# Moving the residual additions of the ssm and ff layers from VectorE to GpSimd, with a new order of steps

## The chip, the cores and the metric

The kernel runs on one core of a Trainium2 chip. The metric is the device time of one execution in microseconds (us). Five engines work side by side, each with its own queue of instructions: TensorE (PE; its weight loads are listed as PEld), VectorE (DVE), ScalarE (ACT), GpSimd (POOL) and SyncE (SP). SP does nothing here but start transfers (DMA), and ACT starts some as well. Semaphores tie the engines together.

## The reference, cut to what matters

Two layers run over x with B=2, N=1024 tokens and C=256 features. All of it is fp32, and layernorm here has no weights of its own.

```python
# layer 0: attention and MLP, modulated by a condition vector per batch element
ada = silu(c @ ada1_w + ada1_b) @ ada2_w + ada2_b           # six vectors per batch
x = x + gate_msa * modulate(layernorm(attention(x)), shift_msa, scale_msa)    # 16 heads
x = x + gate_mlp * modulate(layernorm(gelu(x @ fc1 + b) @ fc2 + b), shift_mlp, scale_mlp)
# layer 1
emb = silu(t) @ ada_w + ada_b                               # six vectors again
norm = layernorm(x) * (1 + scale_msa) + shift_msa
x = x + gate_msa * (gelu(norm @ ssm_w1 + b) @ ssm_w2 + b)              # 256 -> 256 -> 256
norm2 = layernorm(x) * (1 + scale_mlp) + shift_mlp
x = x + gate_mlp * (gelu_tanh(norm2 @ ff_w1 + b) @ ff_w2 + b)          # 256 -> 512 -> 256
```

The two additions to x in layer 1 are the residuals that the change is about.

## The kernel before

**Tiling.** The 2 x 1024 tokens are four chunks of 512 (two per batch element), and each chunk has two halves of 256 tokens. The four attention groups of four heads in a chunk are units. x lies in SBUF as fp32 in `x_all`, 128 tokens of a tile on the partitions and 256 features in a row. An fp32 product is made of three matmuls, high by high, low by high and high by low part (`product`, L1005), so every left operand has to be split first: ScalarE writes the high part (`...hi`, `hh`), VectorE or GpSimd subtracts it to get the low part (`...lo`).

**What sets the order.** A table `ORDER` (L72 to L173) lists 1272 steps by name. Every engine walks the whole table and carries out the steps of its own kinds only, so that the table sets the order on each engine, on SP's queue and on ACT's DMA queue, each of them strictly in order. `numbered()` walks the same table to hand out PSUM banks (8), buffers for gelu results (2), for the split hidden values (3) and for q and k (`p_qk_buf`, 2 slots), and to number the semaphores. A step that needs a buffer waits for the step that gave it back.

**The steps, by name.** The last two numbers of a name are chunk and half.

- Front: `q`, `k`, `pq`, `pk` are products on PE; `qhi`, `khi`, `pqhi`, `pkhi` split them on ACT (L694, L645) and `qlo`, `klo`, `pqlo`, `pklo` on DVE (L861, L835). Groups 2 and 3 of the heads go through DRAM: SP stores them (`qst`, L495/L496, `kst`, L502/L503), and loads queries (`qa`, L510) and keys (`ka`, L479 and L485) back in another layout. Groups 0 and 1 need no such way. The slot of a `qst` is free when its store has landed. `s1` (L1127, PE) makes scores from which `max` (L876, DVE) takes the row maxima; `s2` and `exp` (L740, ACT) make the probabilities, `pv` (PE) the sums. `ld/adb`, `ld/xt0` and `ld/fc2` are loads of 1.5, 0.5 and 1 MB from ACT's queue.
- Layer 1, per chunk and half: `bn` (DVE, L794, L797) takes mean and variance; `rstd` (POOL, L607, L609) the reciprocal deviation; `z` (DVE, L983) normalises into `tz[h]`; `T2`, `T3` (PE, L1031) transpose it; `T3hi` (ACT) and `T3lo` (DVE, L851) modulate and split; `up` (PE) multiplies by the first matrix; `gelu` and `hh` (ACT, L762, L771); `lo` (POOL, L601) the low part; `dn` (PE) the second product; `y` (DVE, L989) multiplies by the gate, back into `tz[h]`; `res` (DVE, L997) adds `tz[h]` to `x_all`; `shift` (POOL, L619) adds a bias vector to `x_all`.
- After `res/ssm` the same half goes on with `bn/4`. After `res/ff` SP sends the half out (`out`), and `cen/1` of the next chunk may overwrite `tz[h]`, from which that chunk's `upd` and `T1` follow.

There are 16 `res` steps: ssm and ff, four chunks, two halves. One adds 128 partitions by 512 elements.

Of the kernel before, what the change touches and what calls it, by code (L numbers as in the profile page):

```python
# [20 lines left out]
T = CH // P  # L21
# [55 lines left out]
    s1/0/0/3 ada/0/1 pkhi/2 max/0/0/2/0 qst/1/1 max/0/0/2/1 v/0/0 max/0/0/3/0 pq/2 ld/adb max/0/0/3/1 qa/0/3 ld/xt0 in/adb vev/0/0 ld/fc2
    pklo/2 v/0/1 ka/0/1 pqhi/2 pq/3 pqlo/2 pkhi/3 vev/0/1 pklo/3 s1/0/1/0 pqhi/3 ada/0/2 ldxT/2 max/0/1/0/0 pqlo/3 split/ssm1 ld/ssm2
    mT/0/0 s1/0/1/1 ld/ff2 max/0/1/0/1 ada/0/3 ld/xt1 in/ssm2 max/0/1/1/0 mhi/0/0 split/ff1 mlo/0/0 s1/0/1/2 in/xt0 max/0/1/1/1 md/0/0
    s1/0/1/3 s1/0/2/0 max/0/1/2/0 ada/1/0 max/0/1/2/1 in/fc2 max/0/1/3/0 s1/0/2/1 xhi/2/0 ada/1/1 adaE/0 xhi/2/1 max/0/1/3/1 xlo/2/0 rT/0  # L80
    ada/1/2 rE/0 max/0/2/0/0 mod/0 xlo/2/1 max/0/2/0/1 mT/0/1 in/ff2 s1/0/2/2 mhi/0/1 max/0/2/1/0 s2/0/0/0/0 ada/1/3 mlo/0/1 max/0/2/1/1
    md/0/1 q/2/0 in/xt1 max/0/2/2/0 exp/0/0/0/0/0 split/fc2 vec/0 max/0/2/2/1 exp/0/0/0/0/1 adaE/1 s2/0/0/0/1 qhi/2/0 s1/0/2/3 s2/0/0/1/0
    exp/0/0/0/1/0 qlo/2/0 upb/0 exp/0/0/0/1/1 max/0/2/3/0 qst/2/0 s2/0/0/1/1 exp/0/0/1/0/0 max/0/2/3/1 s1/0/3/0 exp/0/0/1/0/1 pv/0/0/0
    max/0/3/0/0 exp/0/0/1/1/0 max/0/3/0/1 qa/1/0 exp/0/0/1/1/1 s1/0/3/1 s2/0/1/0/0 max/0/3/1/0 mT/0/2 exp/0/1/0/0/0 pv/0/0/1 max/0/3/1/1
    mhi/0/2 exp/0/1/0/0/1 mlo/0/2 s2/0/1/0/1 o/0/0 s1/0/3/2 md/0/2 s2/0/1/1/0 max/0/3/2/0 exp/0/1/0/1/0 upb/1 split/ssm2 ldx/3
    exp/0/1/0/1/1 max/0/3/2/1 oT/0/0 exp/0/1/1/0/0 s2/0/1/1/1 on/0/0 exp/0/1/1/0/1 s1/0/3/3 shift/1/1/1 pv/0/1/0 ldx/2 exp/0/1/1/1/0
    max/0/3/3/0 exp/0/1/1/1/1 max/0/3/3/1 s2/0/2/0/0 split/ff2 s1/1/0/0 exp/0/2/0/0/0 rT/1 mT/0/3 max/1/0/0/0 qa/1/1 pv/0/1/1 mhi/0/3
    exp/0/2/0/0/1 mlo/0/3 max/1/0/0/1 rE/1 s2/0/2/0/1 o/0/1 s1/1/0/1 md/0/3 s2/0/2/1/0 exp/0/2/0/1/0 max/1/0/1/0 upb/2 mod/1 exp/0/2/0/1/1
    max/1/0/1/1 s1/1/0/2 exp/0/2/1/0/0 shift/1/0/1 upbs pv/0/2/0 max/1/0/2/0 exp/0/2/1/0/1 max/1/0/2/1 shift/1/1/0 s1/1/0/3 s2/0/2/1/1
    max/1/0/3/0 s1/1/1/0 vec/1 exp/0/2/1/1/0 oT/0/1 qa/1/2 max/1/0/3/1 shift/1/0/0 exp/0/2/1/1/1 s2/0/3/0/0 on/0/1 exp/0/3/0/0/0 mT/1/0  # L90
    pv/0/2/1 exp/0/3/0/0/1 max/1/1/0/0 mhi/1/0 max/1/1/0/1 s2/0/3/0/1 o/0/2 s1/1/1/1 mlo/1/0 s1/1/1/2 exp/0/3/0/1/0 max/1/1/1/0 md/1/0
    oT/0/2 exp/0/3/0/1/1 s2/0/3/1/0 max/1/1/1/1 s2/0/3/1/1 exp/0/3/1/0/0 on/0/2 vec/2 pv/0/3/0 exp/0/3/1/0/1 qa/1/3 max/1/1/2/0
    exp/0/3/1/1/0 s1/1/1/3 max/1/1/2/1 exp/0/3/1/1/1 s1/1/2/0 max/1/1/3/0 s2/1/0/0/0 pv/0/3/1 exp/1/0/0/0/0 max/1/1/3/1 exp/1/0/0/0/1
    max/1/2/0/0 s2/1/0/0/1 o/0/3 s1/1/2/1 max/1/2/0/1 s2/1/0/1/0 exp/1/0/0/1/0 oT/0/3 max/1/2/1/0 exp/1/0/0/1/1 mT/1/1 q/2/1 on/0/3
    mhi/1/1 exp/1/0/1/0/0 mlo/1/1 exp/1/0/1/0/1 max/1/2/1/1 md/1/1 s1/1/2/2 shift/1/2/0 s2/1/0/1/1 qhi/2/1 s1/1/2/3 max/1/2/2/0 O/0/1
    exp/1/0/1/1/0 ldxT/3 qlo/2/1 O/0/0 shift/1/3/1 exp/1/0/1/1/1 max/1/2/2/1 Ohi/0/0 s1/1/3/0 pv/1/0/0 max/1/2/3/0 Ohi/0/1 shift/1/3/0
# [2414 lines left out]
```

## Time and profile before

| | us |
|---|---|
| median of 3 runs (lowest, highest) | 390.3 (388.61, 394.31) |
| the profiled execution: its own time | 392.82 |
| the profiled execution: its span, first to last instruction | 391.1 |
| busy: PE | 356.0 |
| busy: DVE | 246.9 |
| busy: ACT | 231.9 |
| busy: POOL | 177.1 |

Busy times are those of the profiled execution. They cover all stages together. Whether an engine holds the others up in a stage is read from windows of time and from the waits. Outside the span lie 392.82 - 391.1 = 1.7 us. A row of a timeline that reads "x2" stands for two instructions in a row; its bracket gives the idle time of the engine before it and what ended it.

### The profile page before, as it was taken

To read this page: it belongs to the slowest core of one execution; us is meant where nothing else is said; L and a number is where in the kernel's file an instruction comes from. 1 tells how busy PE (TensorE), PEld (TensorE's weight loads), DVE (VectorE), ACT (ScalarE), POOL (GpSimd) and SP (SyncE) were. 2 spreads that over 40 slices of the span, in tenths; PEclk is the share of its full clock that TensorE was granted. 3 is DMA by queue.
4 is the path that set the end of the run, shared out by engine and by line. 5 is a ranking of instruction groups with operands and counts; after the bars stand their busy time and mean duration, and the time that the engine had idled before them with its cause. 6 is when DMAs were issued, how large, how long until landed. Compare 5 with 4: busy or idle time off the path is not lost. (4 is left out here: it accounts for less than half of the span.)

```text
span 391.1 us, 7654 instructions
## 1 busy us (share of the span) xinstructions
PE 356.0 (91%) x2606; PEld 289.2 (74%) x2606; DVE 246.9 (63%) x565; ACT 231.9 (59%) x440; POOL 177.1 (45%) x185
## 2 busy tenths in 40 slices
...
PEclk9789655799999999999999999999999999997797
...
GB/s 231 239 238 302 307 206 136 132 155 174 158 166 101 2 83 42 105 2 58 42 1 42 4 42 3 26 3 28 3 0 2 1 29 29 0 2 0 0 30 34
DMA packets 20182, 30.90 MB, mean 79 GB/s; under 512 B 1933, under 2 KB 12807, under 8 KB 20136
## 3 DMA queue, kind: packets, MB, share of 16 engines
...
## 5 line engine op out<-in xcount | busy, mean ns | idle before, releaser
L601 POOL TENSOR_TENSOR p_hid<-p_gelu,p_hid 128x512 fp32r<-128x512 f32 x56 | 73.2, 1310 | 70.7 <-ACT p_hid L771 70.3
L876 DVE TENSOR_REDUCE p_nmax<-ps 128x2 f32<-128x512 f32 x128 | 82.4, 682 | 24.5 <-PE ps L1127 21.6
L740 ACT ACTIVATE p_probs<-ps 128x512 f32<-128x512 f32 x128 | 68.5, 602 | 17.2 <-PE ps L1139 15.4
L619 POOL TENSOR_TENSOR x_all<-x_all,p_vec 128x512 f32<-128x512 f32 x32 | 41.1, 1290 | 46.0 <-DMA p_vec<-pmod_dram 22.1
L1005 PE MATMUL ps<-p_fc_hi,p_hid 128*128 128x256 f32 x256 | 52.8, 289 | 0.7 <-POOL p_hid L601 0.7
L762 ACT ACTIVATE p_gelu<-ps,p_column 128x256 f32<-128x256 f32 x64 | 26.8, 469 | 28.9 <-PE ps L1005 27.7
L1005 PEld LDWEIGHTS ps<-p_fc_hi,p_hid 128*128 128x128 f32 x256 | 41.5, 188 | 3.2 <-POOL p_hid L601 1.2
L1005 PE MATMUL ps<-p_m_hi,p_fc_hi 128*128 128x256 f32 x128 | 36.8, 287 | 0.0
L762 ACT ACTIVATE p_gelu<-ps,p_upb_mod 128x256 f32<-128x256 f32 x48 | 20.1, 470 | 27.9 <-PE ps L1005 27.7
L771 ACT ACTIVATE p_hid<-p_gelu 128x512 fp32r<-128x512 f32 x56 | 35.2, 632 | 2.0 <-PE ps L1005 0.5
L1005 PE MATMUL ps<-p_fc_lo,p_hid 128*128 128x256 f32 x128 | 36.0, 281 | 0.0
L1005 PE MATMUL ps<-p_m_lo,p_fc_hi 128*128 128x256 f32 x128 | 35.8, 280 | 0.0
L1005 PE MATMUL ps<-p_m_hi,p_fc_lo 128*128 128x256 f32 x128 | 35.7, 279 | 0.0
L1151 PE MATMUL ps<-p_probs,p_v 128*32 128x512 f32 x256 | 34.9, 627 | 0.0
L1127 PE MATMUL ps<-p_ka,p_qa 49*128 49x256 f32 x256 | 30.7, 327 | 4.5 <-issue 3.2
L1127 PEld LDWEIGHTS ps<-p_ka,p_qa 49*128 49x128 f32 x256 | 22.6, 202 | 16.1 <-issue 10.9
L1139 PE MATMUL ps<-p_qa,p_ka 51*128 51x512 f32 x128 | 29.6, 475 | 0.0
L989 DVE TENSOR_TENSOR p_tz<-ps,p_vec 128x512 f32<-128x512 f32 x16 | 11.0, 688 | 27.2 <-PE ps L1005 27.0
L607 POOL TENSOR_TENSOR p_veps<-p_mv,p_eps 128x2 f32<-128x2 f32 x32 | 6.7, 209 | 47.3 <-DVE p_mv L797 47.2
L1005 PE MATMUL ps<-p_ff_hi,p_hid 128*128 128x256 f32 x128 | 26.0, 287 | 2.1 <-POOL p_hid L601 2.1
L1139 PEld LDWEIGHTS ps<-p_qa,p_ka 51*128 51x128 f32 x128 | 12.4, 194 | 17.6 <-issue 16.1
L1005 PEld LDWEIGHTS ps<-p_m_hi,p_fc_hi 128*128 128x128 f32 x128 | 24.1, 188 | 1.0 <-DVE p_m_lo L855 0.4
...
## 6 DMA issues: line engine op xcount, KB each, us to landing
...
```

The source lines that it names most:

```text
L601: pool.tensor_tensor(hid[:, TOOK[of][0], 1, :], gelu_out[:, TOOK[("gelu",) + step[1:]][0], :], hid[:, TOOK[of][0], 0, :].bitcast(F32), ALU ...
L607: pool.tensor_tensor(veps[:, at, :], mv[:, at, :, 1], (eps0 if L < 3 else eps1)[:, :], ALU.add).then_inc(s_eps, 1)
L619: pool.tensor_tensor(tiles(m, h), tiles(m, h), vec[:, m // NCH, SHIFT[L], :].rearrange("p (o c) -> p o c", o=1).broadcast_to([P, 2, C]), A ...
L740: act.activation(probs[:, kt, 2 * p + e, :], ps[:, TOOK["s2", a, g, kt, p][e], :], ACT.Exp, scale=SCALE).then_inc(s_exp, 1)
L762: done = act.activation(gelu_out[:, TOOK[step][0], i * HALF:(i + 1) * HALF], ps[:, bank, i * HALF:(i + 1) * HALF], ACT.Gelu_apprx_tanh if ...
L771: act.activation(hid[:, TOOK[step][0], 0, :], gelu_out[:, TOOK[("gelu",) + step[1:]][0], :], ACT.Identity).then_inc(s_h_hi, 1)
L876: dve.tensor_reduce(nmax[:, u % 2, e, 0, at:at + 2], ps[:, TOOK["s1", a, g, j][e], :].rearrange("p (t n) -> p t n", t=2), axis=AX.X, op=AL ...
L989: dve.tensor_tensor(tz[h][:, :, :], ps[:, TOOK["dn", what, m, h, 0][0], :].rearrange("p (t c) -> p t c", t=2), vec[:, m // NCH, GATE[what] ...
L1005: last = pe.matmul(dst, left[a][k], right[w][k], start=start and k == 0 and i == 0, stop=stop and k == n - 1 and i == 2, skip_group_check= ...
L1127: last = pe.matmul(banks[e][:, t * KEYS:(t + 1) * KEYS], qa[64 * e:64 * e + R_MAX, g, p, q0:q0 + P], ka[64 * e:64 * e + R_MAX, g * PAIRS + ...
L1139: last = pe.matmul(bank, ka[64 * e:64 * e + R_END, g * PAIRS + p, kt * P:(kt + 1) * P], qa[64 * e:64 * e + R_END, g, p, :], start=True, st ...
L1151: last = pe.matmul(dst[STRIP * h:STRIP * (h + 1), :], v_sb[:, b, kt, at:at + STRIP], probs[:, kt, h, :], start=kt == 0, stop=kt == KT - 1)
```

## The change

The `res` branch is taken out of VectorE's walk and put into GpSimd's, with the same two waits, the same operands and the same semaphore. The table `ORDER` is replaced by another arrangement of the same 1272 steps; no step is added or dropped. ACT's switches between function tables, counted along its order, go from 24 to 28.

```diff
@@ ORDER, second line of each (steps are moved all over the table, by up to 105 places)
-    xlo/1/0 qhi/0/1 masks pq/1 pqhi/0 whi/v wlo/v qlo/0/1 pk/0 in/proj pqlo/0 qst/0/1 q/1/0 silu biashl pqhi/1 pk/1 pkhi/0 ld/fc1 pqlo/1
+    xlo/1/0 pqhi/0 ada1 whi/v masks khi/0/1 wlo/v q/1/0 qhi/0/1 biashl pq/1 silu qlo/0/1 ld/proj pk/0 ld/fc1 in/proj klo/0/1 qst/0/1
...
@@ in gpsimd(pool), after the branch "lo"
+            elif kind == "res":
+                _, what, m, h = step
+                xt = x_all[:, m * T + 2 * h:m * T + 2 * h + 2, :]
+                pool.wait_ge(s_y, upto("y", what, m, h))
+                pool.wait_ge(s_shift, upto("shift", 3 if what == "ssm" else 4, m, h))
+                pool.tensor_tensor(xt, xt, tz[h][:, :, :], ALU.add).then_inc(s_res, 1)
@@ in vector(dve), after the branch "y"
-            elif kind == "res":
-                _, what, m, h = step
-                xt = x_all[:, m * T + 2 * h:m * T + 2 * h + 2, :]
-                dve.wait_ge(s_y, upto("y", what, m, h))
-                dve.wait_ge(s_shift, upto("shift", 3 if what == "ssm" else 4, m, h))
-                dve.tensor_tensor(xt, xt, tz[h][:, :, :], ALU.add).then_inc(s_res, 1)
```

In the changed file GpSimd's lines behind the new branch and ACT's lines stand six lower: `res` is L608, `rstd` L613 and L615, `shift` L625, and ACT's L694 is L700, L645 is L651.

**SP's queue in the front.** Before, two pairs of stores of q (`qst/1/0`, `qst/1/1`: L495, L496) stand ahead of the keys (`ka/0/1`: L479, L485), with the queries `qa/0/2` and `qa/0/3` (L510) and the store of k (L502, L503) between them:

```order
L495 DMA pq_dram<-p_qk_buf 128x2x512
L496 DMA pq_dram<-p_qk_buf 128x512
L510 DMA p_qa<-pq_dram 48x2x512 x2
L502 DMA pk_dram<-p_hid 128x2x256
L503 DMA pk_dram<-p_hid 128x256
L495 DMA pq_dram<-p_qk_buf 128x2x512
L496 DMA pq_dram<-p_qk_buf 128x512
L510 DMA p_qa<-pq_dram 48x2x512 x2
L479 DMA p_ka<-p_mask_neg 1x4x256 x2
L485 DMA p_ka<-pk_dram 48x4x256 x2
```

Now, the same stretch:

```order
L502 DMA pk_dram<-p_hid 128x2x256
L503 DMA pk_dram<-p_hid 128x256
L495 DMA pq_dram<-p_qk_buf 128x2x512
L496 DMA pq_dram<-p_qk_buf 128x512
L510 DMA p_qa<-pq_dram 48x2x512 x2
L479 DMA p_ka<-p_mask_neg 1x4x256 x2
L485 DMA p_ka<-pk_dram 48x4x256 x2
L510 DMA p_qa<-pq_dram 48x2x512 x2
L495 DMA pq_dram<-p_qk_buf 128x2x512
L496 DMA pq_dram<-p_qk_buf 128x512
```

The store of k moved ahead of `qst/1/0`, the keys ahead of `qa/0/3`, and the store `qst/1/1` from before the keys to the end of the stretch.

**ACT in the same stretch.** Before, `qhi/1/1` (L694 into `p_qk_buf`) and `pkhi/2` (L645, 128x256) stand ahead of the three loads (L462, L709, L462), and `pqhi/2` behind them:

```order
L694 ACTIVATE p_hid<-ps 128x256
L694 ACTIVATE p_qk_buf<-ps 128x512
L645 ACTIVATE p_qk_buf<-ps,p_one_rows,p_low_sign 128x256
L462 DMA p_adb_raw<-in_L_cond_ada_w 128x2x1536
L709 DMA x_all<-in_x 128x4x256
L462 DMA x_all<-in_L_cond_fc_w 128x8x256
L645 ACTIVATE p_qk_buf<-ps,p_one_rows,p_low_sign 128x512
```

Now:

```order
L700 ACTIVATE p_qk_buf<-ps 128x512
L651 ACTIVATE p_qk_buf<-ps,p_one_rows,p_low_sign 128x512
L651 ACTIVATE p_qk_buf<-ps,p_one_rows,p_low_sign 128x256
L462 DMA p_adb_raw<-in_L_cond_ada_w 128x2x1536
L715 DMA x_all<-in_x 128x4x256
L462 DMA x_all<-in_L_cond_fc_w 128x8x256
L700 ACTIVATE p_qk_buf<-ps 128x512
L651 ACTIVATE p_qk_buf<-ps,p_one_rows,p_low_sign 128x512 x2
L651 ACTIVATE p_qk_buf<-ps,p_one_rows,p_low_sign 128x256
```

The three loads moved ahead of `qhi/1/1` (the L700 that follows them), and `pkhi/2` (the last L651) behind `pqhi/2` and `pqhi/3`.

**GpSimd from layer 1 of chunk 2 on.** Before, from `shift/4/2/0` (L619) over `lo/ssm/2/1/0`, `lo/ff/2/0/0` and `lo/ff/2/0/1` (L601 x3) to `lo/ff/2/1/0`; L607 and L609 are `rstd`:

```order
L619 TENSOR_TENSOR x_all<-x_all,p_vec 128x512
L601 TENSOR_TENSOR p_hid<-p_gelu,p_hid 128x512 x3
L607 TENSOR_TENSOR p_veps<-p_mv,p_eps 128x2
L609 TENSOR_TENSOR p_rstd<-p_veps,p_mhalf 128x2
L607 TENSOR_TENSOR p_veps<-p_mv,p_eps 128x2
L609 TENSOR_TENSOR p_rstd<-p_veps,p_mhalf 128x2
L619 TENSOR_TENSOR x_all<-x_all,p_vec 128x512
L607 TENSOR_TENSOR p_veps<-p_mv,p_eps 128x2
L609 TENSOR_TENSOR p_rstd<-p_veps,p_mhalf 128x2
L601 TENSOR_TENSOR p_hid<-p_gelu,p_hid 128x512
```

Now, from the two shifts on; the L608 is `res/ssm/2/1`, the L601 behind it `lo/ff/2/0/0`, and the last L601 `lo/ff/2/0/1`:

```order
L625 TENSOR_TENSOR x_all<-x_all,p_vec 128x512 x2
L601 TENSOR_TENSOR p_hid<-p_gelu,p_hid 128x512
L613 TENSOR_TENSOR p_veps<-p_mv,p_eps 128x2
L615 TENSOR_TENSOR p_rstd<-p_veps,p_mhalf 128x2
L613 TENSOR_TENSOR p_veps<-p_mv,p_eps 128x2
L615 TENSOR_TENSOR p_rstd<-p_veps,p_mhalf 128x2
L608 TENSOR_TENSOR x_all<-x_all,p_tz 128x512
L601 TENSOR_TENSOR p_hid<-p_gelu,p_hid 128x512
L613 TENSOR_TENSOR p_veps<-p_mv,p_eps 128x2
L615 TENSOR_TENSOR p_rstd<-p_veps,p_mhalf 128x2
L601 TENSOR_TENSOR p_hid<-p_gelu,p_hid 128x512
```

An addition of a residual stands between `lo/ssm/2/1/0` and `lo/ff/2/0/0`, and `rstd` of chunk 3's first layernorm moved ahead of it.

**GpSimd at the very end.** Before, from `rstd/4/3/1` to the last three low parts (L601 x3):

```order
L607 TENSOR_TENSOR p_veps<-p_mv,p_eps 128x2
L609 TENSOR_TENSOR p_rstd<-p_veps,p_mhalf 128x2
L601 TENSOR_TENSOR p_hid<-p_gelu,p_hid 128x512
L619 TENSOR_TENSOR x_all<-x_all,p_vec 128x512
L601 TENSOR_TENSOR p_hid<-p_gelu,p_hid 128x512 x3
```

Now, from `res/ssm/3/1` on:

```order
L608 TENSOR_TENSOR x_all<-x_all,p_tz 128x512
L613 TENSOR_TENSOR p_veps<-p_mv,p_eps 128x2
L615 TENSOR_TENSOR p_rstd<-p_veps,p_mhalf 128x2
L601 TENSOR_TENSOR p_hid<-p_gelu,p_hid 128x512
L625 TENSOR_TENSOR x_all<-x_all,p_vec 128x512
L601 TENSOR_TENSOR p_hid<-p_gelu,p_hid 128x512 x2
L608 TENSOR_TENSOR x_all<-x_all,p_tz 128x512
L601 TENSOR_TENSOR p_hid<-p_gelu,p_hid 128x512
L608 TENSOR_TENSOR x_all<-x_all,p_tz 128x512
```

The last four steps are `res/ff/3/0`, a low part, and `res/ff/3/1`; the low parts themselves stand in the order of before.

## Rows read from the trace of the kernel before

**Rows 1.** the page, parts 1 and 2: busy by engine, granted clock

```profile
PE 356.0 (91%) x2606; PEld 289.2 (74%) x2606; DVE 246.9 (63%) x565; ACT 231.9 (59%) x440; POOL 177.1 (45%) x185
...
PEclk9789655799999999999999999999999999997797
```

**Rows 2.** windows of 10 us; busy time (x instructions) of each engine, clock, DMA

```profile
core 0: us, PE busy (x) PEld busy (x) DVE busy (x) ACT busy (x) POOL busy (x), PEclk, DMA share, GB/s
40.00:50.00 10.00, 6.83 (x45) 6.06 (x44) 7.42 (x18) 1.08 (x3) 1.33 (x2) 0.61 1.06 306
110.00:120.00 10.00, 10.00 (x80) 9.35 (x81) 6.38 (x14) 6.14 (x12) 4.79 (x5) 1.00 0.58 206
270.00:280.00 10.00, 10.00 (x84) 9.57 (x83) 4.48 (x13) 5.98 (x14) 5.65 (x6) 1.00 0.01 3
290.00:300.00 10.00, 8.39 (x69) 5.17 (x66) 6.64 (x18) 8.53 (x16) 5.57 (x7) 1.00 0.01 2
350.00:360.00 10.00, 5.41 (x28) 4.96 (x28) 6.03 (x17) 2.07 (x5) 4.62 (x7) 0.81 0.00 0
```

**Rows 3.** timeline of the front; start, length, engine, line, operation, [idle before]

```profile
33.06 0.37 SPq L495 DMA_DIRECT2D pq_dram<-p_qk_buf  x1
...
35.02 0.38 ACTq L462 DMA_DIRECT2D p_adb_raw<-in_L_cond_ada_w  x1
...
37.00 0.96 SPq L485 DMA_DIRECT2D p_ka<-pk_dram  x2
...
37.31 1.23 ACT L645 ACTIVATE p_qk_buf<-ps,p_one_rows,p_low_sign 128x512 fp32r<-128x512 f32 x2 [4.55 <-DMA pq_dram<-p_qk_buf]
...
38.93 0.50 PE L1127 MATMUL ps<-p_ka,p_qa 49*128 49x256 f32 x4 [1.32 <-DVE p_qa L835]
...
47.72 0.80 PE L1127 MATMUL ps<-p_ka,p_qa 49*128 49x256 f32 x4 [3.17 <-issue]
```

**Rows 4.** DMA issues between 28 and 60 us; KB each, us to landing

```profile
x_all<-in_L_cond_fc_w ACTq DMA_DIRECT2D x1, 1024.0 KB, 19.7
```

**Rows 5.** groups of instructions by line; xcount, busy us, mean ns, idle before

```profile
L601 POOL TENSOR_TENSOR p_hid<-p_gelu,p_hid 128x512 fp32r<-128x512 f32 x56 | 73.2, 1310 | 70.7 <-ACT p_hid L771 70.3
...
L619 POOL TENSOR_TENSOR x_all<-x_all,p_vec 128x512 f32<-128x512 f32 x32 | 41.1, 1290 | 46.0 <-DMA p_vec<-pmod_dram 22.1 <-PE ps L1031 13.5 <-DVE p_tz L983 10.5
...
L762 ACT ACT_TABLE_LOAD x14 | 18.0, 1283 | 0.3
...
L997 DVE TENSOR_TENSOR x_all<-x_all,p_tz 128x512 f32<-128x512 f32 x16 | 14.1, 882 | 0.4
...
L740 ACT ACT_TABLE_LOAD x9 | 11.5, 1283 | 0.2
```

**Rows 6.** timeline of VectorE from 350 us to the end

```profile
353.56 0.73 DVE L983 TENSOR_SCALAR p_tz<-x_all,p_mv,p_rstd 128x256 f32<-128x256 f32 x2 [1.12 <-POOL p_rstd L609]
...
356.41 0.69 DVE L997 TENSOR_TENSOR x_all<-x_all,p_tz 128x512 f32<-128x512 f32 x1
...
366.79 0.69 DVE L997 TENSOR_TENSOR x_all<-x_all,p_tz 128x512 f32<-128x512 f32 x1
...
369.64 1.67 DVE L983 TENSOR_SCALAR p_tz<-x_all,p_mv,p_rstd 128x256 f32<-128x256 f32 x2 [1.09 <-POOL p_rstd L609]
...
377.73 1.28 DVE L997 TENSOR_TENSOR x_all<-x_all,p_tz 128x512 f32<-128x512 f32 x1
...
383.74 0.69 DVE L997 TENSOR_TENSOR x_all<-x_all,p_tz 128x512 f32<-128x512 f32 x1
```

**Rows 7.** timeline of GpSimd from 350 us to the end

```profile
369.57 1.27 POOL L601 TENSOR_TENSOR p_hid<-p_gelu,p_hid 128x512 fp32r<-128x512 f32 x1
...
377.17 1.29 POOL L601 TENSOR_TENSOR p_hid<-p_gelu,p_hid 128x512 fp32r<-128x512 f32 x1 [3.19 <-ACT p_hid L771]
379.98 1.26 POOL L601 TENSOR_TENSOR p_hid<-p_gelu,p_hid 128x512 fp32r<-128x512 f32 x1 [1.52 <-ACT p_hid L771]
```

**Rows 8.** timeline of TensorE at the start of the last chunk

```profile
319.60 0.36 PE L1005 MATMUL ps<-p_ff_hi,p_hid 128*128 128x256 f32 x1 [0.88 <-POOL p_hid L601]
```

More of the change, by code:

```diff
@@ L77 @@
[L77 to L96, printed above, removed]
```

182 lines of the change are left out of this document (101 added, 81 removed).

## The prediction

> **What bounds the kernel now.** First the page's busy times. PE works 356.0 us of 391.1, DVE 246.9, ACT 231.9, POOL 177.1 [rows 1]. So 391.1 - 356.0 = 35.1 us are all that PE idles, and no other engine is near its limit over the whole. The windows of 10 us say where. From 110 to 280 us PE reads 10.00 in almost every window (first and last shown), with POOL at 4.79 and 5.65; there attention fills every hole. The idle time lies in the front (6.83 at 40 to 50 us), in the stretch in which attention runs out (8.39 at 290 to 300) and in the tail (5.41 at 350 to 360) [rows 2].
>
> Second, the clock. The 40 slices are 9.78 us each; slices 4 to 7, about 39 to 78 us, read 6, 5, 5 and 7 [rows 1], and the window 40 to 50 has 0.61 [rows 2]. PE is granted the lower of its two levels, 1.2 instead of 2.4 GHz, for some 30 us there, and so does the work of about 15. It fell while PE was idle much of the time, which the 6.83 shows.
>
> Third, what PE waits for in the front. At 38.93 it waits 1.32 us behind ACT's `pqhi/2`, which had itself waited 4.55 us, to 37.31, for the store of q issued at 33.06, because that store holds the buffer. At 47.72 it waits 3.17 us for nothing that the profile names ("issue"); its one late input is the keys, issued at 37.00 behind ACT's loads that begin at 35.02 [rows 3]. The last of those loads took 19.7 us to land [rows 4]. Transfers, not engines, set this stretch: the DMA share is 1.06 [rows 2].
>
> **The change part by part.** *The additions.* Sixteen adds leave DVE, 14.1 us in all, 882 ns each by the mean [rows 5], 0.69 where nothing disturbs them [rows 6]. The trace shows no such add on POOL. From below its cost is 0.69, the add on DVE; from above 1.31, POOL's subtraction of the same shape. The nearest row is POOL's `shift`, fp32 from two SBUF operands, 128x512: 1290 ns [rows 5]. I take 1.29. POOL then has 177.1 + 16 x 1.29 = 197.7 us of 391 and DVE 232.8. Neither becomes the bound, so an add costs only where it stands on the path or ahead of a step on it.
>
> The Trainium skill, GPSIMD Engine Reference, section 4.1, speaks against the change: it tells the reader to leave elementwise work on VectorE, since two-input operations run about twice as slow on GpSimd. Its section 3.1 has 1.96 for an add. The rows give 1290 / 690 = 1.87; by the page's ratio an add would take an estimated 1.35 us, and the tail below would cost 0.1 more.
>
> *Tail (chunk 3).* No other chunk is left to cover anything. `res/ssm/3/0` (356.41) is hidden: `bn/4` of that half stands behind other DVE work. `res/ssm/3/1` (366.79) is on the chain, with bn, rstd, z and T3 behind it: + (1.29 - 0.69) = + 0.6. `res/ff/3/0` (377.73 on DVE) now lies on POOL between the low parts at 377.17 and 379.98. Its operand is ready at 377.7, POOL is free at 378.46, and it ends at 379.75: hidden, with 0.2 to spare; without that cover the last `dn/ff` would be late by up to 1.3. `res/ff/3/1` (383.74) is the last addition, with only the output transfer behind it: + 0.6 [rows 6, 7]. Sum + 1.2, from 0 (an add no dearer than on DVE) to 2.5 (the cover gone).
>
> *Chunk 2, 280 to 325 us.* PE already waits 0.88 us for POOL's low part at 319.60 [rows 8]. In the new order `res/ssm/2/1` stands directly ahead of `lo/ff/2/0/0`, for which `dn/ff/2/0/0` waits, and `res/ff/2/0` ahead of `lo/ff/2/1/0` and of the chain `cen/1`, `upd`, `T1` that starts chunk 3. That is 2 x 1.29 = 2.6 on the path. Queued behind these adds on POOL are the low parts and `rstd`; ACT's gelu buffers and PE wait for those. Below, nothing: if DVE, which was the busier engine here (6.64 against POOL's 5.57 at 290 to 300 [rows 2]), gives back as much. Above, all four adds of chunk 2 in the path, 5.2. The new order also spends attention's last units earlier, so less is left to fill. I take 2.6.
>
> *Function tables.* Four more switches at 1283 ns [rows 5], 5.1 us of ACT. Most lie in the middle, hidden by PE's saturation; three come between the MLP's gelus and the last `exp`s of chunk 2. From 0 to 5.1; I take 1.
>
> *Middle, 110 to 280 us.* PE cannot gain where it reads 10.00, and POOL has half of its time to spare [rows 2]: 0.
>
> *Front.* The keys now go out ahead of `qa/0/3` and `qst/1/1`, so the 3.17 at 47.72 should go. In exchange ACT starts the 3 MB of loads before it even splits `qhi/1/1`, so the store of q (33.06 before) goes out behind them and behind the keys, and `pkhi/2` waits for that buffer; `pklo/2` and then the scores of group 1, at 38.93 before, wait in turn. Gain at most 3.17 + 1.32 = 4.5 [rows 3]. Loss: the keys, issued 2 us behind the same loads, came 47.7 - 37.0 = 10.7 us later; a store issued at 34 that fares alike lands at 44.7, some 6 us after the 38.93 at which PE wants what hangs on it [rows 3], less the scores of groups 0, 2 and 3 that can run meanwhile. Ends - 4.5 and + 6; I take - 1, since the keys' gain is sure and of the loss about 3.5 is left after that filler.
>
> *Sum.* 1.2 + 2.6 + 1 + 0 - 1 = + 3.8. Against the profiled execution, 392.8 + 3.8 = 396.6. That execution was 2.5 above the median of the runs, 390.3, so for the median 394.
>
> **The rivals.** *Slower: the store of q decides the front.* Place: the wait of `pkhi/2` on ACT. If the store shares the queues as the load with 19.7 us did [rows 4], PE stands still some 6 us at the first scores of group 1, net of the keys' gain + 3, and its clock stays low for longer; with 4.8 for the rest, 390.3 + 8 to 12 = 398 to 402. It decides once the store lands after about 44 us. For it: a DMA share of 1.06 [rows 2]. Against: the store issued at 33.06 had landed by 37.31 [rows 3].
>
> *Faster: the front is what matters.* With the keys early and no new wait the 4.5 us are gained. If the full clock also comes back 10 us sooner with them, 5 more come, since at half clock 10 us hold the work of 5 [rows 1]. 390.3 - 9.5 + 1.2 = 382, at best 379 with the chunk 2 term at nothing. For it: the low clock followed sparse work. Against: other loads, moved, still have to land.
>
> *No change at all, or contention that moves.* A DVE add beside a POOL step took 1.28 instead of 0.69 (377.73, POOL's step from 377.17 to 378.46), and `z` at 369.64 took 1.67 instead of 0.73 beside POOL's 369.57 [rows 6, 7]. Both ended after POOL's step did. Taking the adds from DVE frees 16 x (0.88 - 0.69) = 3.1 us of such blocking; giving POOL 20.6 us more makes `z` meet it more often. If four of chunk 2 and 3's `z` pairs do, that is 4 x 0.94 = 3.8, and the forecast is 398; if the blocking that goes away counts instead, 390. The Trainium skill, SBUF — State Buffer, section on who interferes with whom, describes a port pair that VectorE and GpSimd hold in turn for whole instructions; the trace agrees, with 1.28 and 1.67.
>
> **How the numbers follow.** Within the forecast, 386 to 398: 0.63, of which contention either way is 0.2. Slower, 398 to 403: 0.24, mostly the store. Faster, 379 to 382.5: 0.13. The predicted time is that of the likeliest, 394. The range, 385 to 402, takes in the front's bounds (- 4.5, + 6) with the others at their values and leaves out most of the faster case. A change of 2%, 7.8 us, is about what a measurement of this kernel can tell from none: faster below 382.5, slower above 398.1.
>
> **What would show it.** POOL's L608 x16 near 1.29 us and POOL near 198 us busy. In the tail 1.2 us more from the last `dn/ssm` to the end. PE's waits for POOL's low parts up by some 2.6 between 280 and 325. No wait "issue" of 3 us at `s1/0/2/0`, and in its place one behind `pkhi/2`. Wrong would be a half-clock stretch that is much shorter or longer than 30 us, since 10 us of it are worth more than any add; or PE waiting in 110 to 280.

## The result, and the profile after

| | before | after |
|---|---|---|
| median of 10 runs, us (lowest, highest) | 391.49 (388.6, 396.12) | 415.87 (412.09, 421.46) |
| profiled execution, us (its span) | 392.82 (391.1) | 418.74 (417.0) |

The ratio is 1.0606, with a 95% interval of 1.0549 to 1.0662. Ratios here and below leave out disturbed runs and can differ from the quotient of the medians, most for late_new below (1.029 against 1.043). The changed kernel is slower by 24 us; the prediction was 394, from 385 to 402. The profiled execution of after lies 2.9 us above its median.

The page of after, busy times and granted clock, answers to [rows 1]:

```profile
PE 368.3 (88%) x2606; PEld 298.1 (71%) x2606; DVE 242.8 (58%) x549; ACT 237.3 (57%) x444; POOL 196.0 (47%) x201
...
PEclk9778555699899999999999989999998999997787
```

PE idles 417.0 - 368.3 = 48.7 us instead of 35.1, so 13.6 us of the 25.9 between the spans are waits. The other 12.3 are PE's own busy time, 368.3 instead of 356.0 for the same 2606 matmuls: more of it at the lower clock (in the mean 0.903 of full speed, before 0.933).

To see where, the span is cut at three steps that all kernels here have: the first scores of chunk 1 (`s1/1/0/0`), the first MLP product of chunk 2 (`up/fc/2/0/0`) and that of chunk 3 (`up/fc/3/0/0`). This makes front, middle, chunk 2 and tail. Windows of before (the columns are length, then busy time and instructions of PE, PEld, DVE, ACT and POOL, clock, DMA share, GB/s):

```profile
core 0: us, PE busy (x) PEld busy (x) DVE busy (x) ACT busy (x) POOL busy (x), PEclk, DMA share, GB/s
0.00:77.64 77.64, 65.67 (x348) 51.63 (x350) 43.72 (x101) 29.26 (x54) 37.44 (x35) 0.76 0.69 223
77.64:257.56 179.92, 179.37 (x1413) 136.90 (x1410) 139.51 (x320) 135.00 (x256) 74.41 (x81) 1.00 0.23 67
257.56:321.09 63.53, 60.18 (x478) 52.97 (x476) 33.49 (x83) 42.03 (x79) 34.84 (x38) 1.00 0.03 10
321.09:391.10 70.01, 50.76 (x374) 47.70 (x372) 30.14 (x63) 25.62 (x53) 30.42 (x32) 0.90 0.04 13
```

The same four stretches of after:

```profile
0.00:84.42 84.42, 69.00 (x351) 55.40 (x353) 46.14 (x99) 28.35 (x54) 37.26 (x35) 0.70 0.63 201
84.42:276.77 192.35, 187.44 (x1432) 142.44 (x1428) 140.51 (x316) 135.83 (x255) 85.81 (x91) 0.98 0.22 64
276.77:345.62 68.85, 60.19 (x456) 51.22 (x454) 31.61 (x77) 47.09 (x84) 35.62 (x40) 0.98 0.03 9
345.62:417.00 71.38, 51.66 (x372) 49.06 (x372) 24.54 (x58) 26.00 (x53) 37.32 (x38) 0.86 0.04 13
```

The front is longer by 6.8 us, the middle by 12.4, chunk 2 by 5.3 and the tail by 1.4; each of these lengths comes from one execution. In the middle PE's idle time went from 0.6 to 4.9 us and its clock from 1.00 to 0.98. The number of PE's instructions there shows that the new order also moved some work from chunk 2 (478 to 456) into the middle (1413 to 1432). Middle and chunk 2 are therefore read together below: 243.5 us before, 261.2 after.

In the front, a timeline of after, to be held against [rows 3]:

```profile
26.57 0.38 ACTq L462 DMA_DIRECT2D p_adb_raw<-in_L_cond_ada_w  x1
...
32.92 0.38 SPq L495 DMA_DIRECT2D pq_dram<-p_qk_buf  x1
...
46.19 0.56 ACT L651 ACTIVATE p_qk_buf<-ps,p_one_rows,p_low_sign 128x256 fp32r<-128x256 f32 x1 [11.67 <-DMA pq_dram<-p_qk_buf]
...
47.33 1.23 PE L1127 MATMUL ps<-p_ka,p_qa 49*128 49x256 f32 x8 [8.99 <-DVE p_ka L841]
```

ACT's 3 MB of loads begin at 26.57 instead of 35.02. The store of q goes out at 32.92, as early as before (33.06), but whoever waits for its buffer gets on only at 46.19, 13.3 us after, where it was 4.3. PE stands still for 8.99 us. No wait of 3 us for the keys is left at `s1/0/2/0`.

Groups of lines in after, against [rows 5]:

```profile
L608 POOL TENSOR_TENSOR x_all<-x_all,p_tz 128x512 f32<-128x512 f32 x16 | 20.7, 1291 | 21.6 <-DVE p_tz L995 21.5
...
L768 ACT ACT_TABLE_LOAD x15 | 19.2, 1283 | 0.3
...
L989 DVE TENSOR_SCALAR p_tz<-x_all,p_mv,p_rstd 128x256 f32<-128x256 f32 x32 | 18.9, 632 | 7.6 <-POOL p_rstd L615 7.5
...
L746 ACT ACT_TABLE_LOAD x12 | 15.4, 1283 | 0.2
```

The add takes 1291 ns on POOL. The table loads are 27 in these two groups, where they were 23. `z` (now L989) takes 632 ns in the mean; before it was 509 in the same view.

In chunk 2, GpSimd's timeline around `res/ssm/2/1` and `res/ff/2/0`, and the two waits of PE behind them:

```profile
330.54 1.27 POOL L608 TENSOR_TENSOR x_all<-x_all,p_tz 128x512 f32<-128x512 f32 x1 [1.48 <-DVE p_tz L995]
331.77 1.27 POOL L601 TENSOR_TENSOR p_hid<-p_gelu,p_hid 128x512 fp32r<-128x512 f32 x1
...
338.87 1.30 POOL L608 TENSOR_TENSOR x_all<-x_all,p_tz 128x512 f32<-128x512 f32 x1 [1.75 <-DVE p_tz L995]
```

```profile
333.18 0.36 PE L1005 MATMUL ps<-p_ff_hi,p_hid 128*128 128x256 f32 x1 [2.04 <-POOL p_hid L601]
```

```profile
343.54 0.66 PE L1031 MATMUL ps<-ident,x_all 128*128 128x128 f32 x4 [2.21 <-DVE x_all L982]
```

The add at 330.54 ends when the low part behind it starts, and PE waits 2.04 us for that low part. The add at 338.87 stands ahead of chunk 3's first transpose, for which PE waits 2.21.

In the tail GpSimd's last four steps, against [rows 7]:

```profile
402.98 1.29 POOL L601 TENSOR_TENSOR p_hid<-p_gelu,p_hid 128x512 fp32r<-128x512 f32 x1 [4.04 <-ACT p_hid L777]
404.23 1.29 POOL L608 TENSOR_TENSOR x_all<-x_all,p_tz 128x512 f32<-128x512 f32 x1
405.81 1.27 POOL L601 TENSOR_TENSOR p_hid<-p_gelu,p_hid 128x512 fp32r<-128x512 f32 x1 [0.29 <-ACT p_hid L777]
409.62 1.26 POOL L608 TENSOR_TENSOR x_all<-x_all,p_tz 128x512 f32<-128x512 f32 x1 [2.54 <-DVE p_tz L995]
```

`res/ff/3/0` (404.23) lies between the two low parts, as forecast, with 0.29 us to spare.

### The profile page after: what moved, and what is told of

The parts are those of the page before. It is cut to its first block and busy times, and to the rows that moved or that the text cites. A ratio compares the mean times of both kernels' runs of the same rounds, so it can differ in the third digit from the quotient of the medians.

```text
span 417.0 us, 7659 instructions
## 1 busy us (share of the span) xinstructions
PE 368.3 (88%) x2606; PEld 298.1 (71%) x2606; DVE 242.8 (58%) x549; ACT 237.3 (57%) x444; POOL 196.0 (47%) x201
## 5 line engine op out<-in xcount | busy, mean ns | idle before, releaser
L601 POOL TENSOR_TENSOR p_hid<-p_gelu,p_hid 128x512 fp32r<-128x512 f32 x56 | 72.3, 1293 | 65.2 <-ACT p_hid L777 64.8
L746 ACT ACTIVATE p_probs<-ps 128x512 f32<-128x512 f32 x128 | 67.8, 604 | 22.7 <-PE ps L1139 21.8
L625 POOL TENSOR_TENSOR x_all<-x_all,p_vec 128x512 f32<-128x512 f32 x32 | 41.0, 1286 | 41.7 <-DMA p_vec<-pmod_dram 19.2
L1127 PE MATMUL ps<-p_ka,p_qa 49*128 49x256 f32 x256 | 32.3, 338 | 11.1 <-DVE p_ka L841 9.0
L1151 PE MATMUL ps<-p_probs,p_v 128*32 128x512 f32 x256 | 35.9, 636 | 0.9 <-ACT p_probs L746 0.9
L1139 PE MATMUL ps<-p_qa,p_ka 51*128 51x512 f32 x128 | 30.8, 481 | 0.2
L608 POOL TENSOR_TENSOR x_all<-x_all,p_tz 128x512 f32<-128x512 f32 x16 | 20.7, 1291 | 21.6 <-DVE p_tz L995 21.5
L1005 PE MATMUL ps<-p_ff_hi,p_hid 128*128 128x256 f32 x128 | 27.1, 296 | 3.3 <-POOL p_hid L601 3.3
L800 DVE BATCH_NORM_STATS2 p_stats<-ps 128x6 f32<-128x256 f32 x32 | 12.2, 422 | 26.6 <-PE ps L1005 26.6
L1005 PEld LDWEIGHTS ps<-p_ff_hi,p_hid 128*128 128x128 f32 x128 | 21.3, 194 | 4.7 <-issue 2.9
```

Source lines behind the costliest of these rows:

```text
L601: pool.tensor_tensor(hid[:, TOOK[of][0], 1, :], gelu_out[:, TOOK[("gelu",) + step[1:]][0], :], hid[:, TOOK[of][0], 0, :].bitcast(F32), ALU ...
L608: pool.tensor_tensor(xt, xt, tz[h][:, :, :], ALU.add).then_inc(s_res, 1)
L625: pool.tensor_tensor(tiles(m, h), tiles(m, h), vec[:, m // NCH, SHIFT[L], :].rearrange("p (o c) -> p o c", o=1).broadcast_to([P, 2, C]), A ...
L746: act.activation(probs[:, kt, 2 * p + e, :], ps[:, TOOK["s2", a, g, kt, p][e], :], ACT.Exp, scale=SCALE).then_inc(s_exp, 1)
L800: dve.bn_stats(stats[:, h, t, :], tiles[t]).then_inc(s_bn, 1)
L1005: last = pe.matmul(dst, left[a][k], right[w][k], start=start and k == 0 and i == 0, stop=stop and k == n - 1 and i == 2, skip_group_check= ...
```

## The experiments

Two tables are combined below. B is the order of before, A that of after, and `B[:250] + rest of A` means the first 250 steps of B and then all other steps in the order of A. Where nothing else is said, the adds are on GpSimd. The stretches, in us, are those of each run's profiled execution; front, then middle and chunk 2 together, then tail. One execution can lie several us from its kernel's median: that of res_pool_old_order is 4.1 below it, that of late_splice 4.8 above, that of after 2.9 above. A difference of two stretches is therefore not exact to a microsecond, and the ratio, which rests on several executions, stands beside it:

| kernel | adds | median, us | ratio to before (95%) | front | middle + chunk 2 | tail |
|---|---|---|---|---|---|---|
| before | DVE | 391.49 | 1 | 77.6 | 243.5 | 70.0 |
| after | POOL | 415.87 | 1.061 (1.055, 1.066) | 84.4 | 261.2 | 71.4 |
| res_pool_old_order | POOL | 395.75 | 1.014 (1.003, 1.024) | 72.5 | 246.8 | 70.8 |
| res_dve_new_order | DVE | 412.06 | 1.052 (1.037, 1.068) | 81.3 | 258.3 | 70.3 |
| loads_late | POOL | 406.99 | 1.041 (1.030, 1.053) | 76.8 | 256.9 | 71.7 |
| loads_early_old | DVE | 399.50 | 1.022 (1.008, 1.036) | 85.0 | 243.4 | 68.7 |
| front_new_250 | POOL | 402.81 | 1.028 (1.025, 1.032) | 82.5 | 247.0 | 71.6 |
| front_old_250 | POOL | 409.37 | 1.041 (1.033, 1.049) | 75.6 | 262.9 | 70.8 |
| loads_after_keys_old | DVE | 390.02 | 0.999 (0.995, 1.003) | 72.2 | 244.3 | 70.9 |
| keys_first_old | DVE | 398.11 | 1.015 (1.010, 1.020) | 84.5 | 244.0 | 67.8 |
| mid_new | POOL | 403.38 | 1.027 (1.020, 1.033) | 75.7 | 257.0 | 70.4 |
| late_new | POOL | 407.97 | 1.029 (1.025, 1.032) | 78.8 | 257.8 | 72.3 |
| proj_fill | POOL | 408.49 | 1.043 (1.037, 1.049) | 75.4 | 258.7 | 72.0 |
| late_splice | POOL | 402.55 | 1.033 (1.021, 1.045) | 79.8 | 253.9 | 71.9 |

Each batch had its own runs of before.

### The engine or the order

One kernel changes the engine alone, the other the order alone.

```diff
 # res_pool_old_order: the changed kernel with the table of before
-ORDER = A
+ORDER = B
```

> The order of before, with only the engine of the sixteen adds changed (GpSimd). Theory 'order': the new table costs the time, mostly through the store of q in the front and through chunk 2, and the engine alone costs what stands on the path: +1.2 in the tail and up to +3 in chunk 2, 392 to 396 us. Theory 'engine': GpSimd's 16 x 1.29 us, its queue and the blocking of VectorE cost the time, and the order only carries it: 408 to 416 us.

```diff
 # res_dve_new_order: the kernel before with the changed table
-ORDER = B
+ORDER = A
```

> The order of after, with the sixteen adds back on VectorE. Theory 'order': stays at 409 to 414 us, only the tail's 1.2 and some 3 of chunk 2 come back; the store of q still takes some 13 us to land. Theory 'engine': falls to 391 to 397 us.

Windows of res_pool_old_order, the four stretches:

```profile
0.00:72.47 72.47, 63.26 (x348) 50.86 (x350) 43.94 (x101) 29.05 (x54) 37.46 (x35) 0.79 0.72 235
72.47:254.47 182.00, 180.31 (x1413) 137.02 (x1410) 134.84 (x313) 134.99 (x256) 82.44 (x88) 1.00 0.24 68
254.47:319.22 64.75, 60.58 (x477) 53.03 (x476) 29.36 (x79) 41.81 (x79) 39.33 (x42) 1.00 0.03 10
319.22:390.00 70.78, 50.82 (x374) 47.66 (x372) 24.63 (x58) 26.00 (x53) 36.85 (x37) 0.88 0.04 13
```

Windows of res_dve_new_order:

```profile
0.00:81.31 81.31, 66.52 (x353) 53.08 (x354) 45.97 (x99) 28.23 (x54) 37.19 (x35) 0.73 0.64 209
81.31:273.45 192.14, 186.37 (x1433) 141.72 (x1429) 144.98 (x324) 136.26 (x255) 76.53 (x83) 0.99 0.22 65
273.45:339.62 66.17, 59.10 (x455) 49.78 (x454) 31.99 (x80) 47.18 (x84) 31.63 (x36) 1.00 0.02 7
339.62:409.90 70.28, 51.73 (x374) 48.82 (x372) 30.09 (x63) 25.62 (x53) 30.47 (x32) 0.87 0.04 13
```

The engine alone costs 1.4% (0.3 to 2.4), the order alone 5.2% (3.7 to 6.8): theory "order" holds. The front's wait is there with the adds on VectorE too: in res_dve_new_order the store of q reaches its waiter after 12.0 us (some 13 were expected), and PE stands for 8.92 us. By stretches, the adds on POOL cost, in the order of before, 246.8 - 243.5 = 3.3 us in middle and chunk 2 and 0.8 in the tail. In the new order they cost 261.2 - 258.3 = 2.9 and 1.1. In chunk 2 by itself that is 1.2 in the old order (64.75 against 63.53) and 2.7 in the new (68.85 against 66.17). The old order's other 2.1 us lie in the middle. A new wait shows there, of `cen` (L973) on the add that must have read `tz`; the line gives the whole kernel's total, the number of waits and the longest, and 4.0 us of it in three waits are in the middle. That they make the 2.1 us is likely and not shown.

```profile
DVE p_tz L973 <- POOL x_all L608: 7.6, 5, 2.1
```

DVE's busy time fell by the full 14.1 us, to 232.77, only in the old order; in the new one it was 253.0 with the adds and 242.8 without.

### The store of q in the front

In loads_late the changed table has three steps moved back; in loads_early_old the table of before has the same three moved forward.

```diff
 # loads_late, in A
-... q/1/1 max/0/0/0/1 ld/adb qa/0/2 in/ff1 max/0/0/1/0 ld/xt0 ld/fc2 max/0/0/1/1 ... qst/1/1 v/0/0 ...
+... q/1/1 max/0/0/0/1 qa/0/2 in/ff1 max/0/0/1/0 max/0/0/1/1 ... qst/1/1 ld/adb ld/xt0 ld/fc2 v/0/0 ...
```

> The changed kernel with three steps of its table moved: ld/adb, ld/xt0 and ld/fc2 (3 MB on ACT's queue) come behind qst/1/1 instead of 20 to 25 steps ahead of it. Theory 'store': the store of q lands in 4 to 5 us instead of 13, the wait of 9.0 us at the first scores of group 1 shrinks to under 2, and 8 to 12 us come back with it and the clock: 404 to 408 us. Rival 'queue': the keys and queries ahead of the store on SP's queue are enough to hold it up, or the loads, now later, hold something else up as much: 414 to 417 us.

```diff
 # loads_early_old, in B, adds on VectorE
-... q/1/1 in/ff1 ... qst/1/1 ... pq/2 ld/adb max/0/0/3/1 qa/0/3 ld/xt0 in/adb vev/0/0 ld/fc2 ...
+... q/1/1 ld/adb ld/xt0 ld/fc2 in/ff1 ... qst/1/1 ... pq/2 max/0/0/3/1 qa/0/3 in/adb vev/0/0 ...
```

> The kernel before (adds on VectorE, its own order) with the same three loads moved ahead, to behind q/1/1, as early as the changed table has them; nothing else. Theory 'store': the store qst/1/1 now shares the queues with 3 MB, lands some 5 to 8 us later, PE waits for the scores of group 1 by as much: 396 to 401 us. Rival 'queue': since the keys are still behind the store here, it goes out in time and lands in 4 us: 389 to 392 us.

Timeline of loads_late: store, first load, the split that waits for the store, and PE:

```profile
31.75 0.38 SPq L495 DMA_DIRECT2D pq_dram<-p_qk_buf  x1
...
32.65 0.37 ACTq L462 DMA_DIRECT2D p_adb_raw<-in_L_cond_ada_w  x1
...
39.07 0.56 ACT L651 ACTIVATE p_qk_buf<-ps,p_one_rows,p_low_sign 128x256 fp32r<-128x256 f32 x1 [5.72 <-DMA pq_dram<-p_qk_buf]
...
40.21 1.22 PE L1127 MATMUL ps<-p_ka,p_qa 49*128 49x256 f32 x8 [2.05 <-DVE p_ka L841]
```

Timeline of loads_early_old, where the waiting split is `pqhi/2`:

```profile
33.80 0.37 ACTq L462 DMA_DIRECT2D p_adb_raw<-in_L_cond_ada_w  x1
...
36.70 0.37 SPq L495 DMA_DIRECT2D pq_dram<-p_qk_buf  x1
...
45.77 1.23 ACT L645 ACTIVATE p_qk_buf<-ps,p_one_rows,p_low_sign 128x512 fp32r<-128x512 f32 x2 [9.36 <-DMA pq_dram<-p_qk_buf]
...
47.38 0.79 PE L1127 MATMUL ps<-p_ka,p_qa 49*128 49x256 f32 x4 [3.56 <-DVE p_qa L835]
```

With the loads behind the store, the time from its issue to the split that waits for it is 7.3 us instead of 13.3, PE's wait 2.05 instead of 8.99, the front 76.8 instead of 84.4, and 9 us of the median come back (2.0% by the ratios). With the loads ahead of the store in the otherwise unchanged kernel of before, it is 9.1 instead of 4.3, the front is 7.4 longer, and the time 2.2% more. The keys stand behind the store there, so theory "queue" falls as the main cause, and the store's wait is made by the 3 MB. The expected 4 to 5 us in loads_late were not reached. What makes the rest is not shown: the keys and queries are still ahead of the store on SP's queue, and the loads begin 0.9 us behind it, where they began 2.0 us behind it before.

Two more kernels, both with adds on VectorE and the order of before, moved the loads to behind the keys.

```diff
 # loads_after_keys_old, in B
-... pq/2 ld/adb max/0/0/3/1 qa/0/3 ld/xt0 in/adb vev/0/0 ld/fc2 ... s1/0/1/0 pqhi/3 ada/0/2 ...
+... pq/2 max/0/0/3/1 qa/0/3 in/adb vev/0/0 ... s1/0/1/0 pqhi/3 ld/adb ld/xt0 ld/fc2 ada/0/2 ...
 # keys_first_old: besides
-... ada/1/0 ... ada/1/1 ... ada/1/2 ... s2/0/0/0/0 ada/1/3 ...
+... s2/0/0/0/0 ada/1/0 ada/1/1 ada/1/2 ada/1/3 ...
```

> The kernel before (adds on VectorE, its order) with ld/adb, ld/xt0 and ld/fc2 moved behind pqhi/3, some 4 us later than before, behind the keys on the shared queues. Theory 'store' (these 3 MB hold up whatever goes out beside them): the keys land in 4 to 5 instead of 10 us, the wait of 3.2 us at the scores of group 2 goes, and with some of the low clock 3 to 7 us: 385 to 389 us. Rival: the loads are then late themselves (adb and the group's weights) and the time stays at 390 to 394.

> loads_after_keys_old (adds on VectorE, order of before, 3 MB of loads behind pqhi/3) with ada/1/0 to ada/1/2, which waited 3.4 us there for the load of adb, moved behind to ada/1/3. Theory: that wait is filled with scores, and 3 to 5 us come off: 385 to 388 us, ratio 0.985 to 0.992. Rival: TensorE then waits for the same load at ada/1/3 or for the next scores, and the time stays at 390.

PE in loads_after_keys_old, at `ada/1/0`, and in keys_first_old the row maxima `md/0/0` (two transfers of 8 KB) on SP's queue and the `s2` on PE that waits for it:

```profile
43.90 2.69 PE L1086 MATMUL ps<-p_silu,p_adb_raw 128*128 128x2 f32 x12 [3.39 <-issue]
```

```profile
43.90 2.86 SPq L529 DMA_DIRECT2D p_qa<-p_m_rows  x2
```

```profile
57.32 0.79 PE L1139 MATMUL ps<-p_qa,p_ka 51*128 51x512 f32 x2 [8.09 <-DMA p_qa<-p_m_rows]
```

The wait for the keys went, as forecast, and the time did not: in the first kernel PE waits 3.39 us for the load of adb itself. In the second that wait is filled, but the row maxima go out at 43.90, behind ACT's 3 MB and another 1.75 MB that SP's own queue had started from 41.16 on. PE waits 8.09 us for them, to 57.32. Both gains failed to come. In each of these tables something that goes out beside or behind the 3 MB is late, and neither beats the one of before.

### Front, middle and late part one at a time

```diff
 # front_new_250
+ORDER = A[:250] + rest of B
 # front_old_250
+ORDER = B[:250] + rest of A
 # mid_new
+ORDER = B[:250] + A's other steps up to up/fc/2/0/0 + rest of B
 # late_new
+ORDER = B up to up/fc/2/0/0 + rest of A
```

> Adds on GpSimd. The first 250 steps (to about 90 us) stand as in the changed table, all others in the order of before. Theory 'stretches' (the losses of front, middle and chunk 2 are each made by the order in that stretch and add up): the front's 10 to 15 us on top of the 395.8 of the order of before with adds on GpSimd, 404 to 410 us, and a chunk 2 as short as before (lag over it 5 to 6 us). Rival 'carried' (a late front upsets what follows, so that middle and chunk 2 are lost with it): 412 to 418 us.

> Adds on GpSimd. The first 250 steps stand in the order of before, all others as in the changed table. Theory 'stretches': the front's 10 to 15 us come back and the rest stays lost, 402 to 407 us, with no wait of PE over 2 us at the first scores of group 1. Rival 'carried': with a good front all comes back, 393 to 397 us.

> Adds on GpSimd. Steps 1 to 250 and those from the first MLP product of chunk 2 on stand in the order of before, those between in the changed table's. Theory 'stretches': the middle of the changed order costs 4 to 6 us on its own (waits such as the 1.41 at T2/1/1 and what the clock does after them): ratio to before 1.022 to 1.030, 399 to 403 us. Rival: the middle is saturated whatever the order, the loss seen there was the clock's after the bad front: 1.014 as with the order of before, 395 to 397.

> Adds on GpSimd. The order of before up to the first MLP product of chunk 2 (up/fc/2/0/0), from there the changed table's. Theory 'stretches': chunk 2 costs about 6 us more than in the order of before with adds on GpSimd (lag over it 12 instead of 6), 400 to 403 us. Rival 'filler' (chunk 2 is lost only because the changed order has spent attention by then, and here it hasn't): 394 to 398 us.

The medians of front_new_250 (402.81 against 404 to 410), front_old_250 (409.37 against 402 to 407) and late_new (407.97 against 400 to 403) lie outside what was expected. The new front costs the time in the front only (82.5, with a wait of PE of 9.76 us) and leaves middle and chunk 2 at 247.0, as with the old front (246.8). The old front takes 75.6 and leaves middle and chunk 2 at 262.9. PE waits 1.42 us at the first scores of group 1 with it. So "carried" falls: each stretch loses by its own order. The new middle alone reads 257.0 - 246.8 = 10.2 us more in middle and chunk 2, although PE reads 10.00 there before; by the ratios it costs 1.3% (1.027 against 1.014), 5 us. The trace tells why the first is too much for the middle: 4.6 of the 10.2 us are PE's busy time for as many matmuls (1891 against 1890), with the clock at 0.85 and 0.84 in two stretches of 10 us, and 2.56 us are a wait at 91.88, near the place where the two tables meet, for row maxima; the kernel after has no such wait.

loads_late has the new order behind the front with no place where two tables meet, and at the full clock:

```profile
76.80:265.63 188.83, 184.58 (x1433) 140.39 (x1430) 140.61 (x316) 135.83 (x255) 85.87 (x91) 1.00 0.22 65
```

Its middle and chunk 2 take 256.9 us, 10.1 more than in res_pool_old_order, and the ratios agree (1.041 against 1.014, 2.7% or 10.6 us). The middle has 188.83 - 182.00 = 6.8 of that, with 20 more matmuls in it.

The late part alone seemed to cost 257.8 - 246.8 = 11.0, but this kernel has a seam of its own: `dn/ff/1/1/0`, where the two tables meet, waits 2.5 us, which neither table has by itself. A second splice, with the same seam, tells its share.

```diff
 # late_splice, from late_new
-ORDER = B up to up/fc/2/0/0 + rest of A
+ORDER = B up to up/fc/2/0/0 + A's other steps up to pv/3/2/0 + rest of B
 # proj_fill, from late_new; bn and rstd behind the two products move with them
-... proj/3/0 gelu/ssm/2/1/0 proj/3/1 ... dn/ff/2/0/0 ... T3/2/1 ...
+... gelu/ssm/2/1/0 ... proj/3/0 dn/ff/2/0/0 ... T3/2/1 proj/3/1 ...
```

> late_new (adds on GpSimd, order of before up to up/fc/2/0/0, then the changed table) with the rest from pv/3/2/0 on put back into the order of before: the last attention products then stand in the chain of layer 1 again instead of in the MLP ahead of it. Theory 'chain' (from the last MLP product dn/fc/2/1/3 to up/fc/3/0/0 a chain of layer 1 takes 36 to 37 us with adds on GpSimd, whatever TensorE does beside it; work moved ahead of it only makes the part ahead longer): the part up/fc/2/0/0 to dn/fc/2/1/3 falls from 31.2 to 28.4 to 29.5 us, the chain stays at 36.3, together 64.7 to 65.8 instead of 67.4. Rival 'slower chain' (the changed order makes the chain itself slow): the chain falls to 34 or 35 and the part ahead stays at 31.

> late_new (adds on GpSimd, order of before up to the first MLP product of chunk 2, from there the changed table) with two steps moved: proj/3/0 to just ahead of dn/ff/2/0/0 and proj/3/1 to just behind T3/2/1, where the order of before has these two products, with their bn and rstd behind them. Theory 'filler': the waits of 2.05 us at dn/ff/2/0/0 and 0.91 at T3/2/1 close, and the stretch from up/fc/2/0/0 to up/fc/3/0/0 falls from 67.4 by some 3 to 64.5 us (before: 63.5); time 402 -> 399. Rival 'adds': the waits are made by the additions ahead of the low parts on GpSimd, so they move with the chain and stay, 67 us.

Windows of chunk 2, cut at the start of the last MLP product `dn/fc/2/1/3`: late_new, then proj_fill, then late_splice, then loads_late:

```profile
269.10:300.28 31.18, 29.31 (x233) 25.77 (x232) 10.49 (x25) 19.10 (x37) 15.95 (x16) 1.00 0.03 10
300.28:336.54 36.26, 27.76 (x211) 23.01 (x209) 21.80 (x52) 20.47 (x37) 20.59 (x25) 1.00 0.03 9
```

```profile
265.30:296.51 31.21, 29.44 (x232) 25.89 (x232) 10.47 (x25) 19.07 (x37) 15.99 (x16) 1.00 0.03 10
296.51:334.05 37.54, 30.19 (x211) 26.04 (x209) 21.36 (x52) 21.15 (x37) 21.28 (x25) 0.91 0.03 8
```

```profile
269.88:297.41 27.53, 24.62 (x196) 23.09 (x195) 9.80 (x23) 16.79 (x32) 15.76 (x15) 1.00 0.04 11
297.41:333.71 36.30, 32.28 (x245) 25.77 (x246) 19.22 (x54) 22.46 (x41) 20.88 (x25) 1.00 0.03 9
```

```profile
265.63:297.45 31.82, 31.28 (x247) 26.72 (x245) 9.72 (x25) 26.53 (x48) 15.07 (x16) 1.00 0.03 10
297.45:333.69 36.24, 27.77 (x211) 23.02 (x209) 21.80 (x52) 20.48 (x37) 20.56 (x25) 1.00 0.03 9
```

With the old late part behind the seam the chain takes 36.30 us, as it does in late_new (36.26); the part ahead of it falls from 31.18 to 27.53, a little more than expected. PE is busy 32.28 us in the chain instead of 27.76, and idle 4.0 instead of 8.5. That is theory "chain". From the last MLP product on, layer 1 of chunk 2 and the start of chunk 3 hang on each other, and with the adds on GpSimd and the full clock they take as long whatever PE does beside it: 36.32 us in res_pool_old_order, 36.24 in loads_late. With the adds on VectorE it is 35.17 in the kernel before and 34.37 in res_dve_new_order. The changed order spends attention's last products ahead of that chain, in the MLP, so they lengthen the one and don't shorten the other. In these two executions that is 257.8 - 253.9 = 3.9 us, and the seam has the other 7.1; the ratios of the two kernels, 1.029 and 1.033 with overlapping intervals, don't tell them apart. Without a seam the part ahead of the chain takes 31.82 us in loads_late and 28.43 in res_pool_old_order: 3.4 us. With 6.8 for the middle that makes the 10.1. The 14.4 us between after and res_pool_old_order hold 4.3 more, in an execution whose clock is 0.98 in both stretches.

proj_fill missed. PE's wait at `dn/ff/2/0/0` closed, the one at `T3/2/1` (0.90 us) did not, and the stretch did not shorten: PE idles 7.35 us in the chain instead of 8.50, and its busy time, at a clock of 0.91 in that window, grew by 2.43. What the move is worth at the full clock is not shown.

## Why the prediction was wrong

- **The add itself: right.** 1.29 us was taken from `shift`; 1291 ns was measured, and POOL is busy 196.0 us against the 197.7 worked out. The 1.96 of the Trainium skill's GPSIMD Engine Reference, section 3.1, gives an estimate of 1.35 (1.96 x 0.69), a little above what was measured. DVE's 232.8 came only in the old order.
- **Tail, + 1.2: borne out as far as the traces go.** + 1.1 in the new order, + 0.8 in the old, with the cover of `res/ff/3/0` at 0.29 us. But the tails of the four kernels with the old order and the adds on VectorE run from 67.8 to 70.9 us, so a difference of 1 us between two executions is not a measurement.
- **Chunk 2, + 2.6 for two adds on the path: right in place, the size partly by luck, and not all.** The waits are at the two steps named, 2.04 and 2.21 us. The engine's part is 2.7 against after, 1.9 against loads_late with its full clock (68.07 and 66.17), and 1.2 in the old order. The sum had taken the whole 1.29 twice, where the tail's took the difference to VectorE's 0.69. What was missed is the order's part, another 2.6 (66.17 against 63.53 with the adds on VectorE). The text saw that attention's last units were spent earlier and gave that no number.
- **Function tables, + 1:** the four more are there; no run prices them.
- **Middle, 0: this step failed.** "PE cannot gain where it reads 10.00" was right and answered only half of the question. A saturated stretch can still lose: at the full clock, in loads_late, the middle lost 6.8 us against the old order with the same adds, and PE's idle time in it went from 1.7 to 4.3 us; in after the clock fell too. A full reading says that the order of before fills every hole there, not that any order would.
- **Front, - 1: this step failed.** The gain for the keys came. The waiter of the store got on some 1.5 us later than the rough bound of 44.7 and PE stood for 8.99 us, where the sum let 3.5 be left. The filler that was counted on, the scores of groups 2 and 3, stands behind `s1/0/1/0` on PE's queue and could not run meanwhile. The rival that named the store, the place and the buffer was the right one, and its price of 6, or 3 net, was too low by the clock as well. The front came out 6.8 us longer in the trace, not 1 shorter; with the three loads put behind the store it was 76.8, within the spread of the old fronts (72.5 to 79.8).
- **The sum.** 1.2 + 2.6 + 1 + 0 - 1 = 3.8 against 24.4. The engine has about 4 of it in middle, chunk 2 and tail. The order has the rest, some 20. By the ratios 2.7%, 10.6 us, lie in the middle and the late part (loads_late against res_pool_old_order, 10.1 in their traces), and 2.0%, 8 us, come from the place of the three loads in the front (after against loads_late). By the traces the front has some 6 (84.4, 81.3 and 82.5 with the new one, 76.5 in the mean of the seven fronts with the old one listed below).
- **The range** says that it holds the front's two ends with the others at their values. The upper end comes out so (390.3 + 4.8 + 6 = 401.1), the lower does not (390.3 + 4.8 - 4.5 = 390.6, where 385 stands). No end was given for what a permutation of the steps may lose in the middle, which is among the two largest terms.
- **Contention that moves:** `z` rose from 509 to 632 ns, but it is at 610 with the new order and the adds on VectorE, and at 510 with the old order and the adds on GpSimd. It is the order that makes `z` longer, not the added work; that it brings `z` beside GpSimd's steps more often is the likely reason and was not counted. The blocking itself is what the Trainium skill, SBUF — State Buffer, describes in its section on who interferes with whom; the 1.28 and 1.67 us of [rows 6] agree with it.

Open is which steps of the middle cost its 7 us. PE's wait of 1.41 us at `T2/1/1` is one, and other small ones add up; they weren't taken apart.
